# ACT's order of work in a scan tile: the first tap of each batch between the subtractions of the two batches

## What was changed

ACT makes the first tap of batch 0 (of tile n) right behind the subtractions of batch 0 (of tile n-1), then the exp of batch 0, then the subtractions and the first tap of batch 1; the exp of batch 1 comes behind the first states of both batches. No instruction is added or taken away, and the orders of the other engines are as before.

```diff
                     for n in range(1, TILES + 1):
                         for b in range(BATCH):
                             drop(n - 1, b)
-                        if n < TILES:
-                            tap_next(n, 0)
-                        for b in range(BATCH):
-                            exps(n - 1, b)
-                        if n < TILES:
-                            tap_next(n, 1)
+                            if n < TILES:
+                                tap_next(n, b)
+                            if b == 0:
+                                exps(n - 1, 0)
                         for b in range(BATCH):
                             first_state(n - 1, b)
+                        exps(n - 1, 1)
                         if n + 1 < TILES:
                             act.wait_ge(gate_filled, n * 2)
                             split_hi(act, n + 1 + G, (n + 1) % 2)
```

## The program it belongs to

```python
proj = hidden_states @ in_proj_w.T
gate, hBC, dt = jnp.split(proj, [INTER, INTER + CONV_DIM], axis=-1)
xc = conv(pad(hBC), conv_w)                      # 4 taps, one channel each
hBC = jax.nn.silu(xc + conv_b)
hs, Bx, Cx = jnp.split(hBC, [INTER, INTER + G * N], axis=-1)
...
X = hs * dt
Lmat = jnp.exp(segsum(A_dt))                     # exp of differences of cumulative sums
Gm = jnp.einsum('bclhn,bcshn->bclsh', Cc, Bc)
Y_diag = jnp.einsum('bclsh,bcshp->bclhp', Gm * Lmat, X)
states = jnp.einsum('bclhn,bclhp->bchpn', B_decay, X)
...                                              # carried from chunk to chunk
Y_off = jnp.einsum('bclhn,bchpn->bclhp', Cc, prev_states) * sdo
xg = (Y_diag + Y_off + D_res) * jax.nn.silu(gate)
```

## The kernel as it stood

| what | value |
|---|---|
| time, median of 3 runs | 1683.79 us (1683.46 to 1683.87) |
| profiled execution, its own time | 1681.99 us |
| its span in the trace | 1680.3 us |
| PE busy (matmuls) | 1605.2 us, 96% |
| DVE busy | 1240.1 us, 74% |
| ACT busy | 1172.2 us, 70% |
| POOL busy | 699.1 us, 42% |
| granted clock of TensorE, mean | 0.993 |
| L840 ACT, subtractions | x1024, mean 387 ns |
| L846 ACT, exps | x128, mean 1048 ns |
| L501 ACT, first taps, 500 to 1000 us | x58, mean 761 ns |
| L916 DVE, mix | x128, mean 1699 ns |
| ACT idle before silu of hs (L522), released by DVE's taps | 183.8 us, 64 times |
| DVE idle before the taps (L509), released by ACT's first tap | 321.4 us, 65 times |

### Profiler output for the unedited kernel

One profiled execution on the slowest core, in us unless ns is written; L12 is line 12 of the kernel. 1 busy time (PEld: TensorE's weight loads), 2 busy tenths in 40 slices (PEclk: granted clock), 3 DMA queues, 4 the chain that ended last, 5 costly groups with the idle time before them and its releaser, 6 DMA issues. The chain is left out here.

```text
span 1680.3 us, 28479 instructions
## 1 busy us (share of the span) xinstructions
PE 1605.2 (96%) x10404; PEld 1345.6 (80%) x10404; DVE 1240.1 (74%) x2065; ACT 1172.2 (70%) x2321; POOL 699.1 (42%) x486
## 2 busy tenths in 40 slices
PE   5899999999999999999999999999998899999999
PEld 4678878888888888888888888888887688888887
DVE  5888767676766767676766767676766898888896
ACT  3454487888878787888888787878888454444442
POOL 3312255655656565656656565656555000000000
PEclk9999999999999999999999999999999999999999
DMA  3031155454544545454545545454646744333421
GB/s 135 1 113 38 48 170 199 139 197 148 183 162 167 179 151 195 143 200 141 190 155 174 172 157 189 146 199 138 195 151 201 262 151 151 128 117 131 151 101 51
DMA packets 125754, 252.89 MB, mean 151 GB/s; under 512 B 8752, under 2 KB 44720, under 8 KB 123440
## 3 DMA queue, kind: packets, MB, share of 16 engines
q1 hardware_dynamic: 125616, 251.07, 44.1%
HBM read 212.24 MB, written 38.80 MB: 149 GB/s over the span
## 5 line engine op out<-in xcount | busy, mean ns | idle before, releaser
L509 DVE SCALAR_TENSOR_TENSOR hs<-bank,par,hs 128x511 f32<-128x511 f32 (+2 forms) x384 | 286.7, 747 | 330.5 <-ACT hs L501 321.4
L58 PE MATMUL bank<-x_hi,w_hi 128*128 128x512 f32 x1152 | 460.5, 400 | 1.3 <-DVE bc L509 1.3
L60 PE MATMUL bank<-x_hi,w_lo 128*128 128x512 f32 x1152 | 449.4, 390 | 0.0
L59 PE MATMUL bank<-x_lo,w_hi 128*128 128x512 f32 x1152 | 448.9, 390 | 0.0
L840 ACT ACTIVATE em<-rows,cs_tok 128x128 f32<-128x128 f32 x1024 | 306.0, 387 | 2.9 <-DMA rows<-cs_rows 2.9
L155 POOL TENSOR_TENSOR w_lo<-w_raw,w_hi 128x1024 fp32r<-128x1024 f32 x72 | 173.0, 2403 | 210.9 <-ACT w_hi L151 210.9
L60 PEld LDWEIGHTS bank<-x_hi,w_lo 128*128 128x128 f32 x1152 | 216.3, 188 | 45.8
L58 PEld LDWEIGHTS bank<-x_hi,w_hi 128*128 128x128 f32 x1152 | 216.7, 188 | 42.4 <-issue 2.1
L59 PEld LDWEIGHTS bank<-x_lo,w_hi 128*128 128x128 f32 x1152 | 216.8, 188 | 40.4
L980 POOL TENSOR_TENSOR xw<-xd,to_end 128x384 f32<-128x384 f32 x128 | 104.0, 833 | 348.4 <-DVE xd L907 348.4
L989 POOL TENSOR_TENSOR cg<-grow,c_ch 128x768 f32<-128x768 f32 x128 | 233.8, 1848 | 3.2 <-DMA grow<-cs_grow 3.2
(11 more groups left out here) (160 smaller groups left out, 2728.3 us busy)
## 6 DMA issues: line engine op xcount, KB each, us to landing
rows<-cs_rows SPq DMA_DIRECT2D x128, 512.0 KB, 5.1
grow<-cs_grow SPq DMA_DIRECT2D x128, 384.0 KB, 6.6
w_raw<-w_pairs SPq DMA_DIRECT2D x72, 512.0 KB, 3.9
gated<-yg SPq DMA_DIRECT2D x128, 256.0 KB, 6.0
g_raw<-gated SPq DMA_DIRECT2D x15, 2048.0 KB, 8.0
cb<-w_out SPq DMA_DIRECT2D x16, 1024.0 KB, 7.1
xt<-x SPq DMA_DIRECT2D x4, 512.0 KB, 5.2
x_plus_ffn<-cb SPq DMA_DIRECT2D x8, 256.0 KB, 2.1
```

What stands on the lines that cost most here:

```text
L58: pe.matmul(out, a_hi, b_hi, start=first, stop=False)
L59: pe.matmul(out, a_hi, b_lo, start=False, stop=False)
L60: return pe.matmul(out, a_lo, b_hi, start=False, stop=last)
L509: dve.scalar_tensor_tensor(dst[:, back:], bank[:, 0:SEQ - back], now[:, TAPS - 1 - back:TAPS - back], dst[:, back:], ALU.mult, ALU.add).th ...
```

## On the chip

Change in run time: -2.6%.

The kernel takes 1639.42 us after the change (median of 4 runs, 1637.67 to 1643.43) against 1683.62 us before: ratio 0.9742 (of the means), 95% interval 0.9724 to 0.976, so 44.2 us less. The profiled executions' spans differ by 42.9 us (1680.3 and 1637.4 us). The granted clock is 0.994 (0.993 before).

A forecast was written before the change was run, and what follows sets the result against it. The prediction took TensorE to set the period, near 16.5 us, once its wait for ACT's silu went. 62 tiles times 0.43 to 0.67 us, taken as 36 us, off 1683.8 gave 1648 us, range 1637 to 1667.

The forecast's parts named there:

- What bounds: Stage three: TensorE, nearly full, waits 0.67 us a tile for ACT's silu of batch 1; then alone sets about 16.5 us.
- the step that said the bank would be filled by the time of the first tap: ACT's first tap of batch 0 starts near 606.8 instead of 609.08, with its bank filled by then.
- Why the silu was late: The silu waits for DVE's last taps; DVE's chain starts late, idling 5.05 us until ACT's first tap of batch 0.
- The second product: DVE's product of batch 1, 2.22 us, starts near 613.9 instead of 615.02, so the last silu comes about 1.1 us earlier.
- GpSimd's long operation: DVE's product of batch 0 now meets it and may take 2.2 us like its sibling.
- The late exp of batch 1: On ACT, done near 613.1, ahead of the carry's end near 613.9; first state made near 612.0.
- The sum: 62 tiles times 0.43 to 0.67 us, 27 to 42 us, off 1683.8 us; 36 us taken.
- small waits: Part of TensorE's wait of 0.67 us a tile, shown whole by the weight loads, would come back; hence 36 us.
- The other side: GpSimd meeting, later exp and later row loads delay the second product 1.2 us or more: 1690 us; slower, chance 0.04.

## Afterwards

### Why the prediction had the time right and the mechanism only in part

**The main cause.** DVE's product of exp and C·B (batch 1, both inputs in SBUF) and GpSimd's subtraction that makes the low weights, w_lo, exclude each other; the one that starts second waits for the other to end. In the kernel before, w_lo started 1.27 us ahead of the product, and the period of 17.16 us was a loop over both: ACT's unbroken run up to the split of the weights (9.28 us), w_lo (2.41 us and a start delay of 0.08 us), the product (1.08 us behind it), the last taps, the silu and the table load (4.31 us). With the change the product starts 0.31 us ahead of w_lo, the loop is left, and TensorE sets the period, 16.50 us: 0.66 us less in each of 63 tile steps, 41.6 of the 42.9 us between the two profiled spans. What shows it: ACT's old order with w_lo held back behind the product, and nothing else changed, took 1641.98 us against 1683.39 us.

**What bounds: right.** The prediction read that TensorE was nearly full and lost 0.67 us a tile waiting for ACT's silu of batch 1, which its turn (the transpose of hs) needs. After the change that wait is gone, all but 0.8 us, and the period is 16.50 us, near the 16.5 us forecast; ACT's first tap now waits for TensorE, 112.8 us in total. So the step that said the bank would be filled by the time of the first tap did not hold: the tap waited 1.82 us for it in the tile shown, which costs nothing where TensorE sets the period. With 0.75 us of work added on DVE behind the product the time stayed at 1641.57 us, so the silu has slack now.

**Why the silu was late: wrong.** The prediction blamed DVE's late start, 5.05 us idle until ACT's first tap. With that tap alone moved between the subtractions the kernel took 1683.38 us against 1683.27 us, no gain at all: DVE idled 2.71 us ahead of the taps and 0.97 us ahead of the first product, both products were stretched (2.29 and 2.42 us), and the second still started behind w_lo. And nearly the whole gain came (1641.98 us) with DVE still idle for 4.51 us there, when w_lo was held back. A large idle time on an engine with slack elsewhere was taken for the cause.

**The second product: wrong.** The prediction carried its 2.22 us over as the size of the instruction, and asked whether the first product would grow to the same. It takes 1.22 us when it starts first; about 1.0 us of the 2.22 us was a wait, booked as busy. The prediction did not ask which of the two starts first. By its own figures the product would start near 613.9, which is 0.15 us behind w_lo (613.75 in the kernel before), and whenever it started behind w_lo there was no gain. It came 0.31 us ahead of w_lo instead; that the time fell inside the range was in part luck. The first product did meet GpSimd's long operation (cg), as forecast, and took 1.63 us instead of 1.22 us (the forecast allowed 2.2 us). Its partner paid more: the two cg operations together took 4.63 us instead of 3.65 us.

**The late exp of batch 1: read in part.** The prediction asked whether it comes early enough and used the first state's earlier time, but did not say that the gain hangs on it. It is a necessary half: it brings the first states 1.0 us earlier, and with them the carries (DVE's step that passes the states from chunk to chunk) and the product. With the exp of batch 1 put back ahead of the first states the kernel took 1682.3 us. With the late exp alone it took 1682.53 us. Neither half gains anything; together they gain 44.2 us.

**The sum: the term was mis-sized.** The price of TensorE's wait stood in the rows as 26.8 us by the matmuls and 41.5 us by the weight loads, and the prediction took 36 us, expecting small waits to come back. The spans differ by 42.9 us, so nothing of the size allowed for came back; the weight loads' 41.5 us was the right row. The matmuls' figure is smaller because the last matmul is booked beyond its weight load: four matmuls of a turn count 0.66 us and their loads 0.42 us, 0.24 us more, over 62 tiles 14.9 us, and the two rows differ by 14.7 us. The forecast of 1648 us was 8.6 us too high, and its range, 1637 to 1667 us, held the 1639.42 us.

**The other side was closer than it looked.** The prediction gave 4 chances in 100 to a slower kernel and named a second product that comes late by 1.2 us or more. The margin was 0.31 us. One DVE operation of 0.75 us ahead of the product gave the whole gain back, 1683.26 us. It did not get slower than before: in the loop over w_lo it does not matter when the product begins, as long as that is ahead of w_lo's end. Five kernels in which it began 0.46 to 1.28 us behind w_lo's start all took 1682.3 to 1683.6 us.

The Trainium skill, SBUF — State Buffer, section "SBUF: two separate sides", says that the port pair that VectorE and GpSimd share is an exclusive lock, that a VectorE operation with two SBUF inputs takes part in it against a GpSimd operation that reads SBUF, and that the one that starts first holds it for the whole instruction. By that rule w_lo and the product can't overlap. The traces agree: in five kernels in which w_lo started first (the one before, the two with one half of the change alone, the one with the exp of batch 1 back in place, the one with DVE work added ahead) it took 2.40 or 2.41 us and the product ended 1.07 to 1.09 us behind its end, whenever it had started; where the product was first, it took 1.22 us and w_lo 3.17 us.

### What to carry to other kernels

When two instructions of the same form differ in length (1.22 and 2.22 us here), look at what the engine they share a port with does at that moment before taking the longer one as its size; the wait stands in no list of waits. Close the loop of the period in numbers, term by term, until it adds up (17.16 us here), and ask of a reordering which term it takes out; either half of this change takes out none, and gained nothing. Where a gain hangs on who starts first, make it certain with a wait on the engine with slack: one line on GpSimd gave the gain of the reordering to within 2.6 us, and does not rest on a margin of 0.31 us.

### What the runs showed of the hardware

A DVE operation with one input in PSUM and one in SBUF was not stretched by GpSimd at all: three taps took 2.32 us beside cg (608.16 to 610.48, cg from 609.11) and 2.30 us where GpSimd was idle (617.16 to 619.46 in the kernel before, w_lo done at 616.16). The product, with both inputs in SBUF, was stretched, and so were GpSimd's operations: w_lo grew by 0.76 us and the two cg operations by 0.98 us when DVE came first or in between. So POOL's busy time rose by 110.8 us with no work added, in a kernel that got faster.
